# Gate and up weights as 14 loads of 2 MB instead of 28 of 1 MB

**Profile.** The page is one execution under the profiler, slowest core; times in us unless marked ns, Lnnn a source line. Parts: engine busy times, 40 slices in busy tenths (PEclk is TensorE's granted clock), DMA queues, the critical chain, the costliest instruction groups (busy, mean ns, idle before and its releaser), DMA issues.

```text
span 154.3 us, 1995 instructions; the slowest of 8 cores (152.8 to 154.3 us)
## 1 busy us (share of the span) xinstructions
PE 94.1 (61%) x673; PEld 62.5 (40%) x673; DVE 89.8 (58%) x210; ACT 79.6 (52%) x118; POOL 4.5 (3%) x10
## 2 busy tenths in 40 slices
PE   0000698037999996566448655756476647676674
PEld 0000343035788884454336434544322112233253
DVE  0776898989489967447375365553654231243253
ACT  3077995556068766355454455535545243325453
POOL 1001008000000000000000000000000000000000
PEclk9999999955699999999999999999999999999999
DMA  5999999999999999999999999999999999999982
GB/s 171 260 278 308 341 327 331 319 357 350 312 359 357 297 342 348 329 338 350 342 357 333 342 346 338 329 321 350 319 314 310 342 357 332 350 329 331 331 285 82
DMA packets 8795, 49.44 MB, mean 320 GB/s; under 512 B 977, under 2 KB 1873, under 8 KB 3794
## 3 DMA queue, kind: packets, MB, share of 16 engines
q1 hardware_dynamic: 8786, 49.32, 96.1%
HBM read 48.80 MB, written 0.52 MB: 320 GB/s over the span
## 4 chain that ended last, share of the span: by engine, by line
DMA 58%; PE 20%; issue 10%; ACT 5%; DVE 5%; POOL 1%; POOLq 0%; DVEq 0%
DMA stage<-in_down 41%; DMA stage<-in_gate_up 17%; PE ps L293 11%; PE ps L263 6%; ACT w L340 3%; PE ps L315 2%; PE ps L273 1%; DVE x_row L573 1%; DVE stats L422 1%; ACT a_q L355 1%; ACT aT L360 1%; PE ps L252 1%; DVE gate L479 0%; ACT y_parts L376 0%; DVE y L580 0%
## 5 line engine op out<-in xcount | busy, mean ns | idle before, releaser
L293 PE MATMUL ps<-xT,w 128*128 128x256 f16 x448 | 54.5, 281 | 20.8 <-ACT w L340 19.9
L340 ACT CAST w<-stage 128x1024 f16<-128x1024 int32 (+5 forms) x53 | 45.7, 866 | 41.2 <-DMA stage<-in_down 21.8
L468 DVE CAST w<-stage 128x1024 f16<-128x1024 int32 (+5 forms) x53 | 30.7, 581 | 50.0 <-DMA stage<-in_down 25.2
L293 PEld LDWEIGHTS ps<-xT,w 128*128 128x128 f16 x448 | 43.7, 101 | 31.5 <-ACT w L340 13.1
L315 PE MATMUL ps<-w,hid 128*128 128x512 f16 (+1 forms) x112 | 23.8, 354 | 13.0 <-DVE w L468 11.8
L315 PEld LDWEIGHTS ps<-w,hid 128*128 128x128 f16 x112 | 9.7, 97 | 27.0 <-DVE w L468 18.1
L395 ACT ACTIVATE silu<-gate,gs_eff 128x128 f32<-128x128 f32 x28 | 9.7, 394 | 16.8 <-DVE gate L479 16.8
L323 ACT ACTIVATE stage<-stage,x_row,der 128x1024 f32<-128x1024 f32 x8 | 9.5, 1232 | 4.4 <-DMA stage<-in_ctx 4.4
L479 DVE TENSOR_REDUCE up<-ps 128x256 f32<-128x512 f32 x14 | 9.6, 685 | 2.6 <-PE ps L293 2.2
L252 PE MATMUL ps<-ident,a_q 128*128 128x128 f16 x8 | 1.0, 308 | 15.7 <-ACT a_q L355 15.7
L479 DVE TENSOR_REDUCE gate<-ps 128x256 f32<-128x512 f32 x14 | 9.5, 680 | 0.0
(11 more groups left out here) (69 smaller groups left out, 41.1 us busy)
## 6 DMA issues: line engine op xcount, KB each, us to landing
stage<-in_gate_up SPq DMA_DIRECT2D x28, 1024.0 KB, 24.1
stage<-in_down SPq DMA_DIRECT2D x7, 1024.0 KB, 27.4
stage<-in_ctx SPq DMA_DIRECT2D x4, 1024.0 KB, 12.6
stage<-in_down SPq DMA_DIRECT2D x5, 768.0 KB, 24.6
stage<-in_down SPq DMA_DIRECT2D x4, 384.0 KB, 18.0
stage<-in_down SPq DMA_DIRECT2D x4, 256.0 KB, 10.1
x_row<-in_x SPq DMA_DIRECT2D x1, 543.5 KB, 4.0
stage<-in_down SPq DMA_DIRECT2D x2, 192.0 KB, 10.2
```

The source lines that it names most:

```text
L293: mm = pe.matmul(ps[:, bank + a, j * 2 * P:(j + 1) * 2 * P], weights[:, a, k, :], xT[:, k, :, :].rearrange("p m c -> p (m c)"), start=(k = ...
L340: nc.scalar.copy(w16[:, ring_slot(p), mine], stage[:, (p + CTX_SLOTS) % STAGE, mine]).then_inc(act_cast, 1)
L468: V.tensor_copy(w16[:, ring_slot(p), mine], stage[:, (p + CTX_SLOTS) % STAGE, mine]).then_inc(dve_cast, 1)
```

**Old kernel.**

| | before |
|---|---|
| time, median of 3 runs (lowest to highest) | 156.18 us (156.16 to 156.43) |
| the profiled execution's own time | 155.66 us |
| its span on the slowest core (8 cores: 152.8 to 154.3) | 154.3 us |
| TensorE matmul busy | 94.1 us (61%) |
| VectorE busy | 89.8 us (58%) |
| ScalarE busy | 79.6 us (52%) |
| DMA, main queue, share of 16 engines | 96.1% |
| bytes read, mean rate over the span | 48.80 MB, 320 GB/s read and written |
| DMA packets | 8795, of them 3794 under 8 KB |

**Computes.**

```python
x = x + tanh(g_xattn) * (fake_quant(layernorm(x)) @ fake_quant(ctx))      # 128x1024 @ 1024x1024
y = layernorm(x)
gate, up = y @ (gate_t * gate_s).T, y @ (up_t * up_s).T                    # 128x1024 @ 1024x3584, twice
x = x + tanh(g_ffn) * ((silu(gate) * up) @ (down_t * down_s).T)            # 128x3584 @ 3584x1024
```

**Modification.** A gate/up load now brings two neighbouring pieces into two neighbouring slots: the host lays the weights out so that each partition's 16,384 bytes for both pieces are contiguous. `stage` has ten slots, so that pairs do not wrap. A pair is issued once the casts of both former users of its slots are done; casts of both pieces wait for the semaphore of the pair. Pieces of down are loaded as they were, each once the piece ten before it is cast.

```diff
--- before.py
+++ after.py
@@ -29,7 +29,7 @@
 SEED = float(0x5F3759DF)
 GROUP = 2
 PSUM_SLOTS = 2
-STAGE = 9
+STAGE = 10
 RING = 16
 GATE_RING = 4
 LAG = 2
@@ -54,7 +54,7 @@
 
 def flamingo_block(nc, x, ctx_in, gate_up, down, down_s, out, out_turned):
     H = down_s.shape[1]
-    FT = gate_up.shape[0]
+    FT = 2 * gate_up.shape[0]
     KT = H // P
     X_ROW = H + 2 * FT + 7
     GROUPS = FT // GROUP
@@ -73,9 +73,7 @@
         b, _, _, tiles = DOWN[p - FT]
         return tiles * DOWN_BLOCKS[b][1]
 
-    def piece_source(p):
-        if p < FT:
-            return gate_up[p]
+    def down_source(p):
         b, j, first, tiles = DOWN[p - FT]
         width = DOWN_BLOCKS[b][1]
         return down[b][:, j, first * width:(first + tiles) * width]
@@ -144,7 +142,7 @@
         x_in = sem("x_in")
         ctx_arrived = [sem(f"ctx_arrived{s}") for s in range(CTX_SLOTS)]
         down_row_in = sem("down_row_in")
-        piece_in = [sem(f"piece_in{p}") for p in range(PIECES)]
+        piece_in = [sem(f"piece_in{p}") if p >= FT or p % 2 == 0 else None for p in range(PIECES)]
         out_done = sem("out_done")
         pool_step = sem("pool_step")
         ident_ready = sem("ident_ready")
@@ -213,16 +211,23 @@
                 sp.dma_start(stage[:, s, :].bitcast(F32), ctx_in[s]).then_inc(ctx_arrived[s], 16)
             sp.dma_start(down_row[:, :], down_s).then_inc(down_row_in, 16)
 
-            for p in range(PIECES):
-                slot, before = (p + CTX_SLOTS) % STAGE, p - STAGE
-                if before >= 0:
-
-                    sp.wait_ge(act_cast, before + 1)
-                    sp.wait_ge(dve_cast, before + 1)
+            for p in range(0, FT, 2):
+                slot, last = (p + CTX_SLOTS) % STAGE, p + 1
+                if last >= STAGE:
+
+                    sp.wait_ge(act_cast, last - STAGE + 1)
+                    sp.wait_ge(dve_cast, last - STAGE + 1)
                 elif slot < CTX_SLOTS:
 
-                    sp.wait_ge(q_ready, 2 * slot + 2)
-                sp.dma_start(stage[:, slot, 0:piece_words(p)], piece_source(p)).then_inc(piece_in[p], 16)
+                    sp.wait_ge(q_ready, 2 * slot + 4)
+                sp.dma_start(stage[:, slot:slot + 2, :].rearrange("p s n -> p (s n)"),
+                             gate_up[p // 2]).then_inc(piece_in[p], 16)
+            for p in range(FT, PIECES):
+                slot, user = (p + CTX_SLOTS) % STAGE, p - STAGE
+
+                sp.wait_ge(act_cast, user + 1)
+                sp.wait_ge(dve_cast, user + 1)
+                sp.dma_start(stage[:, slot, 0:piece_words(p)], down_source(p)).then_inc(piece_in[p], 16)
             for b, (first, width, _) in enumerate(DOWN_BLOCKS[:-1]):
                 sp.wait_ge(out_ready, b + 1)
                 sp.dma_start(out[:, first:first + width], x1[:, first:first + width]).then_inc(out_done, 16)
@@ -330,7 +335,7 @@
 
                 half, words = piece_words(p) // 2, piece_words(p)
                 mine = slice(0, half) if p < FT else slice(half, words)
-                act.wait_ge(piece_in[p], 16)
+                act.wait_ge(piece_in[p - p % 2 if p < FT else p], 16)
                 if ring_user(p) is not None:
 
                     act.wait_ge(piece_used, ring_user(p) + 1)
@@ -458,7 +463,7 @@
 
                 half, words = piece_words(p) // 2, piece_words(p)
                 mine = slice(half, words) if p < FT else slice(0, half)
-                dve.wait_ge(piece_in[p], 16)
+                dve.wait_ge(piece_in[p - p % 2 if p < FT else p], 16)
                 if ring_user(p) is not None:
 
                     dve.wait_ge(piece_used, ring_user(p) + 1)
@@ -641,7 +646,7 @@
 
     def by_tile(w):
 
-        return w.reshape(FT, P, KT, P).transpose(0, 3, 2, 1).reshape(FT, P, 1, KT * P)
+        return w.reshape(FT // 2, 2, P, KT, P).transpose(0, 4, 1, 3, 2).reshape(FT // 2, P, 2, 1, KT * P)
 
     def by_block(first, width, nf):
 
@@ -649,7 +654,7 @@
         return cols.reshape(FT // nf, nf, P, width).transpose(2, 0, 1, 3).reshape(P, FT // nf, nf * width)
 
     shared = {
-        "gate_up": np.concatenate([by_tile(gate_t), by_tile(up_t)], axis=2).reshape(FT, P, 2 * KT * P),
+        "gate_up": np.concatenate([by_tile(gate_t), by_tile(up_t)], axis=3).reshape(FT // 2, P, 4 * KT * P),
         "down_s": get["L0_ffn_down_s"].reshape(1, H),
     }
     scalars = np.concatenate([get[n] for n in (
```

**After the run.** Run time went up by 0.8%.

The changed kernel takes 157.22 us (median of 6 runs, 157.05 to 157.97) where the kernel before, beside it, takes 156.31 us: a ratio of 1.008, with a 95% interval of 1.006 to 1.010. By that ratio it is 0.8% slower; the two medians differ by 0.9 us, or 0.6%. A ratio in this document compares the fast runs alone, those in which the cores of neither die lag behind at a lower clock, and so it need not be the quotient of two medians. The profiled execution took 157.25 us, and its span on the slowest core is 155.6 us against 154.3 before.

What follows compares the result with a forecast made beforehand. It took transfers to bound the kernel, with pairs, late issue and fewer issues costing nothing that counts. The one term left, 0.4% more rate on gate/up's 86.4 us, gained 0.3 us, giving 155.8 us, range 153.9 to 157.3 us.

Steps and rivals of the forecast that it cites:

- What is left is the rate: Gate/up loads, 29.4 MB or 86.4 us at 340 GB/s: only the byte rate can change the time; 0.3 us gained.
- The 0.4%: Gate/up rate gain carried for rows above 8,192 bytes, from a shallow slope in earlier rows: 0.3 us of 86.4 us.
- transfers bound the kernel: Where the change acts: load waits 41.0% and 17.2% of the last-ending chain, DMA engines always busy from 55 us.
- landing in pairs lies off the path: Gate/up casts: a pair's first piece castable a whole piece later, about 3.1 us, without lengthening the kernel.
- The tenth slot: Load queue of about eight: needing two free slots costs one or two loads; the tenth slot gives one back.
- The slower outcome that it named: Gate/up: 2 MB bursts of eight cores disturb each other, 334 GB/s, 1.5 us longer, end 157.7 us; chance of slower 0.26.

**Why the prediction was wrong.**

It gave 155.8 us, a little faster, and a chance of 0.26 to a slower kernel. Measured were 157.22 us, 0.8% slower by the ratio, and just inside its upper bound of 157.3 us.

**Main cause: transfers of 16,384 bytes make the sixteen DMA engines of a core drift further apart, and every wait is for the last of them.** The length of the transfer was shown to cost time by experiment. With the changed kernel's layout, slots and pairs kept and only each transfer cut to 8,192 bytes, the ratio to the kernel before fell from 1.0064 (1.0036 to 1.0091) to 1.0022 (0.9999 to 1.0046), on one chip in one session: about two thirds of the loss. In another session, kernels with 2 MB loads took 1.0036 (1.0014 to 1.0058) with rows of 8,192 bytes and 1.0088 (1.0061 to 1.0115) with rows of 16,384 (the latter with the last five loads issued early, which left the changed kernel's time as it was). The drift was seen in the traces. In the three traces with transfers of 16,384 bytes the arrivals of the last gate/up load are 4.71 to 5.05 us apart, averaged over the cores; in the four with 8,192 bytes it is 2.94 to 4.04 us, one of them estimated. From the kernel before to the changed one the mean engine is 0.1 us later at that load and the last one 0.96 us, and the kernel ends 2.7 us after the last arrival of its very last load in both, 1.3 us later on the slowest core. No run changed the drift and nothing else, so that the drift carries the loss is read from these arrivals. Why longer transfers drift more was not settled: with rows of 4,096 bytes the spread was wide too (5.51 us) and the kernel slower still (ratio 1.0187, 1.0127 to 1.0246).

**Step that failed: "What is left is the rate", with 0.3 us to be gained.** The sum had one term: rows of 16,384 bytes were to raise the rate of gate/up by 0.4%, or 0.3 us. No such gain shows: the mean arrival at the end of gate/up is 105.70 us before and 105.80 after, though it also differs by up to 0.4 us between traces that move the same rows, so 0.3 us could hide there. But the failing step is that the sum ended with this term. It turned bytes by rate into the time at which a load is there, as if the sixteen engines were one pipe; the row read for it, a DMA share of 1.00 at 340 GB/s, is an average over engines and says nothing of the one behind. What took the place of the 0.3 us gained is the last engine: 0.96 us later at the last gate/up load, and 1.33 us later at the very end on the slowest core.

The 0.4% also came from a misread row. The prediction took 322 GB/s from 111 to 124 us for the narrower rows of the second block of down. By the trace's packets, the weights that this core moved in that stretch still came in rows of 8,192 bytes, those of all other cores too, and the cores moved 321 to 348 GB/s with them. Rows of 6,144 bytes carried most of the bytes in the next stretch, at 343 GB/s (the other row that it read, 325 GB/s from 142 to 149 us, is one of narrow rows, of 1,024 to 3,072 bytes):

```profile
core 6: us, PE busy (x) PEld busy (x) DVE busy (x) ACT busy (x) POOL busy (x), PEclk, DMA share, GB/s
...
124.00:137.00 13.00, 8.65 (x40) 3.50 (x40) 3.64 (x7) 4.64 (x6) 0.00 (x0) 1.00 1.00 343
```

So these two stretches show no slope of rate with row length between 6,144 and 8,192 bytes to carry further.

**Right: transfers bound the kernel.** Waits for loads are 79% of the chain after, 58% before. The Trainium skill, "HBM Reference", section "Specifications (TRN2)", gives about 358 GB/s for a core when both cores of a pair stream. The trace agrees in the long run: the slowest core of the changed kernel moves 336 to 343 GB/s in every stretch from 55 to 137 us, and a little more than that figure, 362, in one slice of 3.9 us.

**Nearly right, or open: landing in pairs lies off the path.** Pairs with transfers of 8,192 bytes took 1.0036 (1.0014 to 1.0058) when loaded as 2 MB and 1.0022 (0.9999 to 1.0046) as twice 1 MB. They may cost 0.2 to 0.4%; the first interval excludes a ratio of 1, the second just includes it. The tenth slot, said to make up for part of it, showed nothing: alone it gave 1.0010 (0.9991 to 1.0029).

**The slower outcome that it named was another one.** It was a lower rate of gate/up, 334 GB/s in place of 340; the rate stayed at 336 to 343. So that the time fell inside the range was luck: no outcome that it described led there by this cause.

Two more explanations that the profile offers don't carry the cost of the long transfers. From 142 to 149 us the slowest core of the changed kernel moves 283 GB/s, before 325; with the last five loads issued early it moved 317, and the ratio was 1.0088 (1.0061 to 1.0115). And TensorE's granted clock fell, from 0.967 to 0.934 of 2.4 GHz as the median of a die, 0.74 from 100 to 111 us on the slowest core, between full speed and 1.2 GHz; on the slowest core TensorE now stands still for up to 3.1 us until the next pair is cast, 1.8 us before. With pairs in transfers of 8,192 bytes it was as low (0.928 and 0.882 by die) and the kernel lost only 0.36%; on the slowest core of the changed kernel it is at full speed again from 124 us on, ahead of the end. What part of those 0.36% the clock has was not measured.

**What to carry to other kernels.**

When a stream of loads bounds a kernel, the rate and the busy share aren't enough: look at the sixteen arrivals of a load, and set the last against the mean. A longer row, with fewer packets, can leave the mean as it is and still end later; here 8,192 bytes did better than 16,384 and 4,096, so row length is to be measured, on all cores at once. Before reading rates as an effect of row length, check by the packets which rows a stretch moved. A dip in rate near the end may only be the leading engines out of work: here, issuing earlier filled the dip without moving the end.

**What was not expected of the hardware.**

- The engines of one core don't even out over a stream of 28 MB: in the changed kernel, on core 4, the sixteen arrivals are 4.0 us apart for the first gate/up load and 7.8 us for the last.
- Filling idle engines did not help the one behind: with the last five loads issued early, the median engine on that core finished the very last load 1.4 us earlier and the last engine at about the same time (153.04 against 152.94 us).
- A packet of 16,384 bytes took 615 ns at the median on core 0 of the changed kernel and one of 8,192 bytes 309 ns: 26.6 and 26.5 bytes per ns. Between these two lengths, joining rows saves next to nothing.
